# Turning the first query and key parts on TensorE, reordering the last batch, and giving ScalarE drains at both ends

**Profiler page.** The page is one execution under the profiler, slowest core; times in us unless marked ns, Lnnn a source line. Parts: engine busy times, 40 slices in busy tenths (PEclk is TensorE's granted clock), DMA queues, the critical chain, the costliest instruction groups (busy, mean ns, idle before and its releaser), DMA issues.

```text
span 674.1 us, 13134 instructions
## 1 busy us (share of the span) xinstructions
PE 551.7 (82%) x4902; PEld 278.6 (41%) x4902; DVE 478.7 (71%) x1045; ACT 582.1 (86%) x510; POOL 242.8 (36%) x297
## 2 busy tenths in 40 slices
PE   5358898887769988998989978998999886976674
PEld 2123444322324533544344534543346453543363
DVE  3968888759816568886796688799786457534667
ACT  0056979999899999999999999999999999999611
POOL 2335614413624304435166303634563122211521
PEclk9687999998879998999999999999999988997979
DMA  6136421510053101234034102413332000110110
GB/s 249 38 74 124 60 52 33 119 37 1 25 134 63 32 2 48 55 56 110 10 87 110 32 9 56 73 51 74 88 71 57 17 26 17 33 25 9 30 20 31
DMA packets 100015, 37.69 MB, mean 56 GB/s; under 512 B 86896, under 2 KB 99312, under 8 KB 99696
## 3 DMA queue, kind: packets, MB, share of 16 engines
q1 hardware_dynamic: 98944, 33.57, 22.6%
q10 hardware_dynamic: 1008, 3.28, 1.3%
HBM read 11.67 MB, written 4.19 MB: 24 GB/s over the span
## 4 chain that ended last, share of the span: by engine, by line
PE 36%; ACT 22%; issue 16%; DVE 14%; POOL 9%; DMA 1%; SPq 1%; ACTq 0%; POOLq 0%; DVEq 0%
PE attended L609 12%; ACT probs L535 10%; ACT capped L527 9%; PE scores L587 8%; PE side L689 5%; PE side L625 4%; PE side L675 4%; POOL probs L504 4%; POOL qk_parts L478 3%; DVE qk_parts L798 2%; POOL inv_std L484 1%; PE side L637 1%; ACT hidden L546 1%; DVE h_parts L855 1%; PE side L645 1%
## 5 line engine op out<-in xcount | busy, mean ns | idle before, releaser
L527 ACT ACTIVATE capped<-scores 128x1024 f32<-128x1024 f32 (+1 forms) x300 | 293.1, 1054 | 51.8 <-PE scores L587 51.7
L535 ACT ACTIVATE probs<-capped 128x2048 f32<-128x2048 f32 (+2 forms) x160 | 289.9, 1812 | 0.2
L609 PE MATMUL attended<-probs,values 128*32 128x256 f32 (+3 forms) x1856 | 163.6, 456 | 31.6 <-POOL probs L504 18.0
L587 PE MATMUL scores<-qT,kT 64*128 64x256 f16 (+3 forms) x928 | 114.6, 310 | 41.5 <-ACT capped L527 34.2
L504 POOL TENSOR_SCALAR_AFFINE_SELECT probs<-probs 128x512 f32<-128x512 f32 x128 | 91.1, 729 | 139.4 <-ACT probs L535 139.4
L484 POOL TENSOR_TENSOR inv_std<-var_eps,minus_half 128x1 f32<-128x1 f32 x64 | 40.1, 629 | 206.1 <-DVE var_eps L729 205.7
L478 POOL TENSOR_TENSOR qk_parts<-qk_norm,qk_parts 128x512 f16<-128x512 f32 x64 | 82.7, 1299 | 66.0 <-DVE qk_parts L798 66.0
L587 PEld LDWEIGHTS scores<-qT,kT 64*128 64x128 f16 x928 | 32.2, 95 | 161.0 <-ACT capped L527 118.7
L609 PEld LDWEIGHTS attended<-probs,values 128*32 128x32 f32 x1856 | 46.2, 112 | 93.7 <-issue 34.2
L625 PE MATMUL side<-w_qkT,xT 128*128 128x512 f32 x128 | 68.3, 662 | 11.3 <-DVE values L754 11.3
L675 PE MATMUL side<-x1T,w1T 128*128 128x128 f16 x1024 | 67.9, 225 | 6.1 <-DMA x1T<-x_parts 2.9
(11 more groups left out here) (64 smaller groups left out, 539.9 us busy)
## 6 DMA issues: line engine op xcount, KB each, us to landing
xT<-in_xT SPq DMA_DIRECT2D x16, 256.0 KB, 3.0
x_res<-in_x SPq DMA_DIRECT2D x32, 128.0 KB, 2.0
out<-y_out SPq DMA_DIRECT2D x32, 128.0 KB, 1.7
hidden<-in_W1T ACTq DMA_DIRECT2D x1, 1024.0 KB, 7.8
hidden<-in_W2T ACTq DMA_DIRECT2D x1, 1024.0 KB, 10.1
qT<-qk_parts SPq DMA_TRANSPOSE x38, 2.8
kT<-qk_parts SPq DMA_TRANSPOSE x38, 2.8
w_qkT<-in_w_qkT ACTq DMA_DIRECT2D x1, 512.0 KB, 3.7
```

The costliest lines, as they stand in the source:

```text
L527: act.activation(capped[:, c:c + 2 * w].rearrange("p (a c) -> p a c", a=2), scores[:, n % 2, :, 0:w], ACT.Tanh, scale=1.0 / (SOFTCAP * HEA ...
L535: act.activation(probs[:, k % PROBS, 0:n], capped[:, c:c + n], ACT.Exp, scale=SOFTCAP).then_inc(probs_ready, 1)
L587: ins = pe.matmul(scores[:, n % 2, bank, off:off + width], kT[r:r + 64, k_slot(b, kt // 4), hp, (kt % 4) * P:(kt % 4 + 1) * P], qT[r:r + 6 ...
L609: ins = pe.matmul(attended[32 * h:32 * h + 32, u % ATTENDED, q:q + width], values[:, value_slot(b * TILES + kt), head * HEAD_VALUES:head * ...
```

**Timings so far.**

| | us |
|---|---|
| median of 3 runs | 677.96 (674.57 to 678.58) |
| profiled execution, its own time | 675.78 |
| span of the profiled execution | 674.1 |
| ACT busy | 582.1 (86% of the span) |
| PE busy | 551.7 (82%) |
| DVE busy | 478.7 (71%) |
| POOL busy | 242.8 (36%) |

**Task.**

```python
q = rms_norm(split_heads(x @ w_q.T)); k = rms_norm(split_heads(x @ w_k.T)); v = split_heads(x @ w_v.T)
scores = einsum('bhqd,bhkd->bhqk', q, k) / sqrt(16)
scores = tanh(scores / 50) * 50
probs = softmax(where(causal, scores, -inf))
y = einsum('bhqk,bhkd->bhqd', probs, v).transpose(0, 2, 1, 3).reshape(B, S, D)
x = layernorm(x + y @ w_o.T)
h = gelu(x @ ternary(W1).T + b1)
out = layernorm(x + h @ ternary(W2).T + b2)
```

**Change tried.**

- Start: the first pair is squared by ACT straight from PSUM and summed by DVE tile by tile (`qr`); ACT also drains and squares tiles 2 and 3; two of its four low parts go from POOL to DVE (`ll`), two of its four high parts from DVE to ACT (`ha`). PE turns the first pair's parts for all head groups, and the second pair's for head group 0 (`pq`), into PSUM, and DVE copies them out; the other head groups of the second pair still go by DMA. The job `hs` and the sums `ts` of the ternary weights move from the front of the lists to later.
- Last batch: queries 0 to 511 as one chunk first, then 768 to 1023, then 512 to 767, whose masked step comes first of its unit's steps.
- Tail: tiles 28 and 29 now have their attention done a chunk earlier. For tiles 30 and 31 ACT drains `yt`, PE turns the normalised tile (`xp`) in place of the DMA, and ACT applies bias and gelu straight from PSUM in eight pieces; for tiles 28 to 31 ACT makes the high part (`sh`), DVE only the low one.
- The accumulate flag of `av` now follows the first piece of a unit. The order lists of all engines are new.

```diff
-CHUNKS = [[(0, 256), (256, 256), (512, 512)], [(0, 512), (512, 512)], [(0, 512), (512, 512)], [(256, 256), (768, 256), (512, 256), (0, 256)]]
...
+CHUNKS = [[(0, 256), (256, 256), (512, 512)], [(0, 512), (512, 512)], [(0, 512), (512, 512)], [(0, 512), (768, 256), (512, 256)]]
...
-        return steps
+        return steps[-1:] + steps[:-1] if diagonal_first else steps
...
-         for s, (groups, masks) in enumerate(steps_of(q0, nq))]
+         for s, (groups, masks) in enumerate(steps_of(q0, nq, (b, q0, nq) == (BATCH - 1, *CHUNKS[-1][-1])))]
...
-sc:157:1 sc:158:0 av:155 sc:158:1 fin:39 sc:159:0 av:156 yt:28 yt:29 sc:159:1 fin:40 av:157 wo:28 fin:41 wo:29 av:158
-av:159 fin:42 fin:43 f1a:28 yt:30 yt:31 f1b:28 wo:30 wo:31 f1a:29 f1b:29 f2a:28 f2b:28 f1a:30 f1b:30 f1a:31 f1b:31
-f2a:29 f2b:29 f2a:30 f2b:30 f2a:31 f2b:31
...
+qka:0 qkb:0 qka:1 qkb:1 qka:2 qkb:2 qka:3 qkb:3 pq:0 pq:1 pq:2 sc:0:0 sc:0:1 pq:3 v:0 v:1 v:2 v:3 sc:1:0 sc:1:1 qka:4
+sc:2:0 qkb:4 qka:5 sc:2:1 qkb:5 sc:3:0 av:0 sc:3:1 qka:7 qkb:7 v:4 pq:4 qka:6 qkb:6 sc:4:0 sc:4:1 v:5 sc:5:0 av:1
+fin:0 av:2 sc:5:1 sc:6:0 fin:1 sc:6:1 sc:7:0 v:6 v:7 av:3 sc:7:1 sc:8:0 sc:8:1 fin:2 sc:9:0 av:4 av:5 fin:3 hs sc:9:1
...
+av:157 av:158 av:159 fin:39 yt:30 yt:31 wo:30 wo:31 f2a:28 f2b:28 f2a:29 f2b:29 xp:30 f1a:30 xp:31 f1b:30 f1a:31
+f1b:31 f2a:30 f2b:30 f2a:31 f2b:31
...
-hsum hs qkb:1 qkb:0 sq:0 qkb:2 rd:0 qkb:3 ra:0 sq:1 rb:0 rd:1 tm:0 ra:1 hi:0:0 rb:1 hi:0:1 tm:1 hi:0:2 v:1 hi:0:3 v:0
-hi:1:0 v:2 hi:1:1 qkb:4 hi:1:2 ts:0 hi:1:3 qkb:5 v:3 sq:2 v:4 rd:2 v:5 ra:2 cp:0 rb:2 tm1:0 cp:1 fin:0 tm:2 cp:2 fin:1
...
+qr:0 qkb:0 hsum qr:1 ra:0 rb:0 tm:0 qkb:1 tx:0 hi:0:2 ll:2 hi:0:3 ll:3 rd:1 pq:0 pq:1 pq:2 ra:1 pq:3 v:0 v:1 rb:1 v:2
+v:3 tm:1 hi:1:0 hi:1:1 hi:1:2 hi:1:3 qkb:4 qkb:5 sq:2 rd:2 ra:2 qkb:7 v:4 pq:4 rb:2 cp:0 tm:2 hi:2:0 cp:1 qkb:6 hi:2:1
+sq:3 rd:3 v:5 fin:0 hi:2:2 cp:2 ra:3 rb:3 hi:2:3 fin:1 tm:3 cp:3 hi:3:0 hi:3:1 hi:3:2 v:6 v:7 fin:2 cp:4 hi:3:3 fin:3
+ts:0 cp:5 hs fin:4 yt:0 fin:5 tm1:0 cp:6 mk1:0 ts:1 wo:0 fin:6 mk2:0 yt:1 cp:7 tm1:1 mk1:1 qkb:8 fin:7 l1:0 wo:1 yt:2
...
+ACT_FIRST = """
+s0:0 s0:1 qkb:2 qkb:3 ha:0 ha:1
+"""
+
+
 GELUS = {25: [0, 1, 2, 3], 55: [4, 5, 6, 7], 65: [8, 9, 10, 11], 95: [12, 13, 14, 15], 105: [16, 17, 18, 19], 135:
-         [20, 21, 22, 23], 139: [24, 25], 153: [26, 27], 160: [28, 29, 30, 31]}
+         [20, 21, 22, 23], 146: [24, 25, 26, 27]}
+
+
+ACT_LAST = """
+ge:28 sh:28 ge:29 sh:29 yt:30 yt:31 xp:30 f1a:30 xp:31 f1b:30 sh:30 f1a:31 f1b:31 sh:31
+"""
...
+TAIL = POSTS - 2
+ACT_SPLITS = POSTS - 4
+
+
+def drained_by_act(kind, a):
+    return kind == "qkb" and a[0] in (2, 3) or kind in ("yt", "xp", "f1a", "f1b") and a[0] >= TAIL
...
                     j, hg = a
-                    sp.wait_ge(parts_ready, j + 1)
-                    src = qk_parts[:, j // 2, j % 2, 256 * hg:256 * (hg + 1)]
-                    sp.dma_start_transpose(turned_to(0, j)[:, 2 * hg:2 * hg + 2, :], src)\
+                    sp.wait_ge(parts_ready, PARTS["lo", (1, j)])
+                    src = qk_parts[:, 2 + j // 2, j % 2, 256 * hg:256 * (hg + 1)]
+                    sp.dma_start_transpose(turned_to(1, j)[:, 2 * hg:2 * hg + 2, :], src)\
                         .then_inc(first_turned[hg], 16)
...
+            for kind, a in tokens(ACT_FIRST):
+                if kind == "ha":
+                    j, = a
+                    high, _, norm = part_views(0, j)
+                    act.wait_ge(linked, LINKED_TO["tm", (0,)])
+                    act.activation(high, norm, ACT.Copy).then_inc(first_high, 1)
+                    continue
+                g, = a
+                p, t = divmod(g, 2)
+                bank = side[SIDE["qkb", a] % SIDE_BANKS]
+                act.wait_ge(side_filled, filled("qkb", g))
+                ins = act.activation(qk_norm[:, p, t, :], bank[:, :], ACT.Square)
+                if kind == "s0":
+                    ins.then_inc(squared, 1)
+                else:
+                    act.activation(qk_raw[:, p, t, :], bank[:, :], ACT.Copy).then_inc(act_drained, 1)
...
+            for kind, a in tokens(ACT_LAST):
+                i, = a
+                if kind == "ge":
+                    gelu(i)
+                elif kind == "sh":
+                    if i >= TAIL:
+                        act.wait_ge(act_drained, ACT_DRAINS["f1b", a])
+                    else:
+                        act.wait_ge(gelu_done, GELU_ORDER.index(i) + 1)
+                    act.wait_ge(side_filled, filled("f2b", split_before(i)))
+                    act.activation(h_parts_of(i)[:, 0, :], hidden[:, i % HIDDEN].rearrange("p f t -> p (f t)"), ACT.Copy,
+                                   scale=h_scale[:, 4:5]).then_inc(high_split, 1)
+                else:
+                    bank = side[SIDE[kind, a] % SIDE_BANKS]
+                    act.wait_ge(side_filled, filled(kind, i))
+                    if kind == "yt":
+                        act.wait_ge(side_filled, filled("wo", i - 2))
+                        act.activation(yT[:, i % 2].rearrange("p k c -> p (k c)"), bank[:, 0:DIM], ACT.Copy)\
+                            .then_inc(act_drained, 1)
+                    elif kind == "xp":
+                        act.wait_ge(side_filled, filled("f1b", i - 2))
+                        act.activation(x1T[:, i % 2].rearrange("p k c -> p (k c)"),
+                                       bank[:, :].bitcast(FP16)[:, 0:2 * DIM], ACT.Copy).then_inc(act_drained, 1)
+                    else:
+
+                        act.wait_ge(h_split, i - HIDDEN + 1)
+                        for f in range(FT // 2):
+                            ft = f + FT // 2 * (kind == "f1b")
+                            ins = act.activation(hidden[:, i % HIDDEN, ft, :], bank[:, f * P:(f + 1) * P], ACT.Gelu,
+                                                 bias=b1_col[:, ft:ft + 1])
+                        ins.then_inc(act_drained, 1)
...
-                                        start=(s == 0 and kt == 0), stop=(k == LAST_STEP[u]), skip_group_check=True)
+                                        start=(s == 0 and kt == pieces[0][1][1]), stop=(k == LAST_STEP[u]), skip_group_check=True)
...
+                elif kind == "pq":
+                    n, = a
+                    hg, p = (0, 1) if n == HGS else (n, 0)
+                    bank16 = side_bank((kind, a))[:, :].bitcast(FP16)
+                    if p:
+                        pe.wait_ge(parts_ready, PARTS["lo", (1, 3)])
+                    else:
+                        pe.wait_ge(first_low, 4)
+                    for which in range(2):
+                        for h in range(2):
+                            for t in range(2):
+                                c, r = which * 512 + h * 256 + t * P, (2 * hg + h) * P
+                                ins = pe.transpose(bank16[:, c:c + P], qk_parts[:, 2 * p + t, which, r:r + P], ident16[:, :])
+                    ins.then_inc(side_filled, 1)
+                elif kind == "xp":
+                    i, = a
+                    bank16 = side_bank((kind, a))[:, :].bitcast(FP16)
+                    pe.wait_ge(x1_ready, i + 1)
+                    for k in range(2 * KT):
+                        ins = pe.transpose(bank16[:, k * P:(k + 1) * P], x1_parts[:, i % 2, k * P:(k + 1) * P],
+                                           ident16[:, :])
+                    ins.then_inc(side_filled, 1)
...
+                if kind == "qr":
+                    g, = a
+                    dve.wait_ge(squared, g + 1)
+                    mark(dve.tensor_reduce(ssq[:, 0, 32 * g:32 * (g + 1)],
+                                           qk_norm[:, 0, g, :].rearrange("p (h d) -> p h d", d=HEAD_DIM), AX.X, ALU.add))
+                elif kind == "pq":
+                    n, = a
+                    hg, c = (0, 256) if n == HGS else (n, 0)
+                    view = bank[:, :].bitcast(FP16).rearrange("p (w h c) -> p w h c", w=2, h=2)
+                    dve.tensor_copy(qT[:, 0, 2 * hg:2 * hg + 2, c:c + 256], view[:, 0])
+                    dve.tensor_copy(kT[:, 0, 2 * hg:2 * hg + 2, c:c + 256], view[:, 1]).then_inc(side_drained, 1)
...
+                elif kind in ("tm", "tx"):
+
                     p, = a
                     dve.wait_ge(linked, LINKED_TO["rb", a])
-                    mark(dve.tensor_tensor(qk_norm[:, p % 2].rearrange("p t (h d) -> p (t h) d", d=HEAD_DIM),
-                                           qk_raw[:, p % 2].rearrange("p t (h d) -> p (t h) d", d=HEAD_DIM),
-                                           rms[:, p % 2, 1, :].unsqueeze(2).to_broadcast([P, 64, HEAD_DIM]), ALU.mult))
+                    if p == 0:
+                        wait_drained(dve, "qkb", int(kind == "tx"))
+                    ts = slice(0, 2) if p else slice(0, 1) if kind == "tm" else slice(1, 2)
+                    n = 32 * (ts.stop - ts.start)
+                    mark(dve.tensor_tensor(qk_norm[:, p % 2, ts].rearrange("p t (h d) -> p (t h) d", d=HEAD_DIM),
```

(151 more changed lines are left out.)

237 lines of the change are left out of this document (120 added, 117 removed).

**Effect.** The kernel now needs 3.6% less time.

The kernel after takes 652.72 us (median of 4 runs, 649.46 to 654.10) where the kernel before took 676.97 in the same comparison: a ratio of 0.9638, with a 95% interval of 0.9589 to 0.9686, or about 24 us less. The profiled execution took 649.46 us, with a span of 647.7 us against 674.1; it was the quickest of the four, so its trace shows 26.4 us of difference, 2 us more than the medians do.

The account below looks back on a forecast made before the run. ACT was taken to bound the middle, almost never idle there, leaving gains mainly at the ends: start 9 to 10 us, tail 6 to 7, tanh saved 1; 678 less 17 gives 661 us, range 650 to 673.

Parts of the forecast that it names:

- the start: Before ACT's first tanh: first tanh 12 to 14 us earlier, not all of it kept, net gain 9 to 10 us.
- the tail: After ACT's last exponential: 40 us before, about 33 us after with two tiles running the whole chain; gain 6 to 7 us.
- The first tanh: Start, on ACT: estimated at 25 to 27 us against 38.87 before, 12 to 14 us earlier.
- the gap before the second chunk: ACT's gap in the start: grows from 5.10 to about 9 us, as nearly full DVE gains copies of the turned parts.
- The middle: Between first tanh and last exponential: ACT work left as it is, apart from four tanh fewer in the last batch, 1 us.
- The way to the other side: DVE work ahead of ACT's needs: first 100 us gaps grow 15 us or more, last-batch waits, about 681 us; slower overall: 0.06.
- the tanh saved: Last batch, on ACT: four tanh instructions fewer, worth 1 us.

**Why the prediction was right, and where it was too small.**

**What was forecast and what came.** The forecast was 661 us (650 to 673) and faster; 652.72 us were measured. The direction was right, and so were the two places named, the start and the tail. The gain was forecast at 17 us and came out at 24.

**The main cause.** After the gaps of its first 90 us ACT is nearly never idle up to its last exponential, so the time is ACT's own work and what stands before it, behind it and in its gaps. The change shortens the start and the tail, by 9.3 and 9.1 us of the trace. With the new start and lists alone the kernel takes 660.14 us (16.6 less than the kernel before beside it), with the new last batch and tail alone 665.21 us (10.8 less); the ratios of the two, 0.9762 and 0.9854, multiply to 0.962, against 0.9638 (0.9589 to 0.9686) for the whole change. In the profiled executions the 26.4 us of span are 9.3 up to the third chunk of queries of the first batch, 3.8 in the attention steps from there to the last batch, 4.3 in the last batch and 9.1 behind the last exponential (rounded).

**The start, forecast at 9 to 10 us: right in size, and in part for another reason.** The first tanh came at 24.88 us (25 to 27 was forecast), the gap before the second chunk grew from 5.10 to 7.88 us (about 9 was forecast), and the third chunk began 9.3 us earlier. The serial transposing DMAs, 1.24 us of issue each, were half of it: with them put back for the first pairs the third chunk began 4.7 us later and the kernel took 657.83 us. What the other half is made of, no run shows. The larger gap was put down to a full DVE that gets the copies of the turned parts as well. DVE does hold it up, but not by the first pair's copies, which ended at 26.9 us: the second pair was turned at 39.78, and the first scores of the second chunk came only at 46.19, behind the products of a further tile for which DVE emptied a bank late, after 5.8 us on the third pair (36.55 to 42.32).

**The tail, forecast at 6 to 7 us: right mechanism, too small.** It was put at about 33 us, because only two tiles would still run their whole chain behind the last exponential, and measured 31.1, from 40.2. With the last batch in its new order but the tail's operations left as they were it measured 35.1 us, and the kernel took 656.52 us: the new order is worth 5.1 us, ACT's drains and splits and the turning on PE 4.0. Not quite four tiles had their whole chain behind it before: tiles 28 and 29 got their output projection at 631.3 and 632.5 us, just ahead of the end of the last exponential at 633.9. In the kernel after, these two have had their first product as well by then. The forecast added up links by durations like those of before and lists none of them, so which were too long can't be shown. One such row is at hand, the second product of a tile: the first of the four in the tail of before took 3.36 us for its 16 matmuls, at a granted clock of 0.54, the three others 1.91 us each at 1.00. In the new tail they took 2.40, then three times 1.91 us:

```profile
652.06 3.36 PE L689 MATMUL side<-w2T,h_parts 128*128 128x256 f16 x16 [3.53 <-DVE h_parts L856]
...
626.22 2.40 PE L811 MATMUL side<-w2T,h_parts 128*128 128x256 f16 x16
...
628.45 1.91 PE L811 MATMUL side<-w2T,qk_raw 128*128 128x256 f16 x16
```

**The middle, forecast at 1 us: the step that failed.** The forecast said that the change leaves the ACT work of the middle as it is, apart from four tanh instructions fewer, and looked for gaps in the first 90 us alone. It missed two terms. The list of gelu places in the diff loses one entry ahead of the last exponential, and with it two table loads of 1.28 us on an engine that has no slack: 18 loads before, 16 after. With the four gelus put in two places again the kernel took 655.35 us, 2.6 more. The Trainium skill says on its page "ScalarE: Activation LUTs", under "Table sets: the hidden batching unit", that activation calls should be grouped by table set; the trace agrees. The second term is about 3 us in the first batch, where ACT waited 2.32 us at 174 us for a chain that led back to POOL's masks, queued behind a low part. Every kernel with the new lists of the first batch has those steps (32 to 36) in 13.6 to 14.1 us, the two kernels with the old ones have them in 16.8. That it goes with these lists is shown; which of their changes there removed it, in POOL's order or in PE's, was not separated.

**The way to the other side did not come.** It was that the new lists put DVE work ahead of what ACT waits for, with gaps growing by 15 us. The mechanism was at work, as the gap before the second chunk shows, but in all the gaps between the first tanh and the third chunk grew by 4.7 us, and the last batch gained. The 681 us given for it don't come out of its terms either: 678, less 13 for the earlier tanh, plus 15, less 7 for the tail and the tanh saved are 673, and a few us of waits more are not 681.

**What stays open.** The new start alone gained 16.6 us in its median, of which its trace shows 12; its profiled execution was 4 us slower than its other three. Whether the new order of the middle costs up to 3 us isn't settled either: with the old one the kernel took 649.91 us, with intervals that overlap.

**What to carry to other kernels.**

Where one engine is saturated, read the whole diff of that engine's program, the number of its table loads included, and look for its waits over the whole trace, not only at the ends: two loads of 1.28 us and one wait of 2.3 us were a fifth of this gain. Transposes in a serial queue ahead of the first useful work are worth moving to an engine that idles there, but a third of the head start was given back where other work stood ahead of the next chunk in the lists (14.0 us at the first tanh, 9.3 at the third chunk). In a tail, first reorder so that fewer items have their chain behind the last heavy step; here it brought 5.1 us, and making the links shorter 4.0.

**What the runs showed of the hardware that was not expected.**

**The granted clock of PE falls in the wait for the last exponentials, and the tail starts at the lower level.** Stretches of the kernel after (span, then busy us and instructions of PE, PEld, DVE, ACT and POOL, granted clock, DMA share, GB/s):

```profile
610.00:616.60 6.60, 3.18 (x36) 1.20 (x36) 0.06 (x1) 6.49 (x7) 1.22 (x2) 0.77 0.02 4
616.60:625.00 8.40, 6.01 (x28) 3.51 (x29) 3.64 (x6) 6.13 (x7) 0.00 (x0) 0.50 0.00 0
625.00:632.00 7.00, 6.22 (x52) 5.04 (x51) 6.14 (x19) 0.60 (x1) 3.02 (x5) 0.84 0.00 1
```

In the 6.6 us before, PE was busy for 3.18; then it has 0.50 of its clock, the 1.2 GHz level, over the first 8.4 us of the tail. The output projection of the last two tiles shows the price in the chain of waits of the same kernel: eight matmuls took 3.75 us, where four of them took 1.06 us earlier, at a granted clock of 1.00:

```profile
76.05 1.06 PE side L781 x4
...
622.67 3.75 PE side L781 x8
```

The 4.0 us that the tail's operations brought hold some of this price; how much isn't shown. With the old operations PE waited 4.58 us for DVE in the middle of the tail, and its next second product took 3.10 us at a granted clock of 0.60. With the new ones the clock is 1.00 in all of the last 17.5 us, and the last three of these products took 1.91 us each.

**A table load costs its 1.28 us and little more.** Adding two loads to a saturated ACT cost 2.6 us in the medians and 2.9 us in the trace. The Trainium skill, on its page "ScalarE: Activation LUTs" under "What ACT_TABLE_LOAD costs", has 1.28 us for the load and 1.38 us for a drain, 2.66 us for every switch; worked out from that, as an estimate, the two loads would have cost 5.3 us. The load itself agrees, the drain isn't seen here, and the measurement decides.

**Equal work in the middle scatters by 4 us from trace to trace.** From step 12 to step 120, without steps 32 to 36, the eight kernels took 376.2 to 380.6 us, and both ends of that range come from the four that have the same lists there. In the kernel with the old tail operations, the longest, ACT had a wait of 2.36 us on scores that is at most 1.1 us long in the others:

```profile
336.88 1.02 ACT L574 ACTIVATE capped<-scores 128x1024 f32<-128x1024 f32 x1 [2.36 <-PE scores L685]
```

PE's granted clock from 320 to 400 us was 0.96 there, and 0.98 in the kernel after. One trace of each kernel thus doesn't show terms of one or two us in this stretch.
